# Opening order of a fused attention and expert layer: constants, output weights and a bias add moved

**Profiler page.** One profiled execution on the slowest core, in us unless ns is written; L12 is line 12 of the kernel. 1 busy time (PEld: TensorE's weight loads), 2 busy tenths in 40 slices (PEclk: granted clock), 3 DMA queues, 4 the chain that ended last, 5 costly groups with the idle time before them and its releaser, 6 DMA issues.

```text
span 402.2 us, 13832 instructions
## 1 busy us (share of the span) xinstructions
PE 316.0 (79%) x4010; PEld 256.0 (64%) x4011; DVE 274.0 (68%) x1088; ACT 223.7 (56%) x660; POOL 222.3 (55%) x368
## 2 busy tenths in 40 slices
PE   0489999999999999976303989999999998999200
PEld 0246666666666666655203989999999998999200
DVE  4757999999999999975762344554455554455296
ACT  1358887777777778853002545555555545555140
POOL 4322457777777777667730344555555545455262
PEclk9999999999999999999555899999999999999755
DMA  6943332212222200001112112222122212121296
GB/s 166 297 137 102 119 122 79 71 66 76 83 80 83 80 30 30 29 28 32 46 60 69 46 55 57 59 65 62 59 65 58 62 53 62 57 65 34 73 352 202
DMA packets 40332, 33.91 MB, mean 84 GB/s; under 512 B 5046, under 2 KB 33112, under 8 KB 40288
## 3 DMA queue, kind: packets, MB, share of 16 engines
q1 hardware_dynamic: 35360, 24.65, 21.3%
q0 software_dynamic: 4352, 8.43, 6.0%
q10 hardware_dynamic: 576, 0.26, 0.2%
HBM read 18.02 MB, written 15.83 MB: 84 GB/s over the span
## 4 chain that ended last, share of the span: by engine, by line
PE 33%; POOL 18%; DMA 13%; issue 13%; DVE 8%; ACT 2%; SPq 1%; POOLq 0%; DVEq 0%; ACTq 0%
PE main_scores L667 11%; POOL expert_rows L426 11%; DMA choice_rows<-y_s,dest 10%; PE main_scores L681 10%; PE main_scores L600 3%; POOL rstd L453 3%; PE mixed L641 2%; DVE x_all L882 2%; DVE x_all L878 2%; POOL rstd L446 1%; POOL values L442 1%; POOL x_all L433 1%; DVE y_s L859 1%; DMA yc<-choice_rows 1%; DVE xtT L854 1%
## 5 line engine op out<-in xcount | busy, mean ns | idle before, releaser
L466 POOL DMA_INDIRECT choice_rows<-y_s,dest x72 | 80.0, 1112 | 91.4 <-DVE y_s L859 79.2
L531 ACT ACTIVATE hT<-main_scores,ex_cur 128x128 f32<-128x128 f32 x288 | 82.3, 369 | 78.0 <-PE main_scores L667 66.5
L667 PE MATMUL main_scores<-xtT,ex_cur 128*128 128x128 f32 x576 | 81.9, 286 | 3.4 <-DVE xtT L854 2.3
L737 DVE TENSOR_REDUCE negmax<-max_scores 128x8 bf16<-128x1024 f32 x64 | 77.7, 1213 | 8.4 <-PE max_scores L568 8.2
L681 PE MATMUL main_scores<-w_sb,hT 128*128 x576 | 80.9, 284 | 0.4 <-ACT hT L531 0.4
L667 PEld LDWEIGHTS main_scores<-xtT,ex_cur 128*128 128x128 f32 x576 | 71.4, 195 | 9.6 <-DVE xtT L854 8.0
L426 POOL DMA_INDIRECT expert_rows<-xrow,slot_i x64 | 64.1, 1002 | 16.9 <-issue 16.1
L681 PEld LDWEIGHTS main_scores<-w_sb,hT 128*128 128x128 f32 x576 | 70.5, 193 | 1.7 <-issue 0.6
L849 DVE COPY ex_cur<-ex_sb 128x644 f32 x72 | 35.8, 498 | 51.0 <-issue 35.3
L513 ACT ACTIVATE probs<-main_scores 128x1024 f32<-128x1024 f32 x64 | 62.1, 1022 | 8.4 <-issue 5.0
L600 PE MATMUL main_scores<-qT,kT 32*128 32x512 f32 x256 | 38.4, 667 | 4.3 <-ACT mT L489 3.9
(11 more groups left out here) (132 smaller groups left out, 487.3 us busy)
## 6 DMA issues: line engine op xcount, KB each, us to landing
xt<-expert_rows SPq DMA_DIRECT2D x72, 64.5 KB, 1.8
choice_rows<-zeros SPq DMA_DIRECT2D x16, 256.0 KB, 2.2
yc<-choice_rows SPq DMA_DIRECT2D x16, 256.0 KB, 5.9
ex_sb<-in_L_ffn_W_dram SPq DMA_DIRECT2D x4, 512.0 KB, 5.0
w_sb<-in_L_ffn_W_dram SPq DMA_DIRECT2D x4, 512.0 KB, 4.2
out_dram<-x_all SPq DMA_DIRECT2D x8, 256.0 KB, 3.8
x_all<-in_x_dram SPq DMA_DIRECT2D x5, 384.0 KB, 6.3
ctx_all<-in_ctx_dram SPq DMA_DIRECT2D x5, 384.0 KB, 6.3
```

Of the source, the lines that this page charges most:

```text
L466: nc.gpsimd.indirect_dma_start(y_dram, bass.IndirectOffsetOnAxis(ap=dest[:, v, :], axis=0), y_s[:, v, :], None, bounds_check=last_row, oob ...
L531: last = nc.scalar.activation(hT[:, v % 2, c, :], H_BANK[v % 2][:, c * P:c * P + P], ACT.Gelu, bias=ex_cur[:, v, FF + D + c:FF + D + c + 1])
L667: last = nc.tensor.matmul(H_BANK[v % 2][:, c * P:c * P + P], ex_cur[:, v, c * P:c * P + P], xtT[:, v % 2, :], start=True, stop=True)
L737: V.tensor_reduce(negmax[:, m % 3, 2 * h:2 * h + 2, 0:J], S_ALL[:, :].rearrange("p (g j k) -> p g j k", g=2, j=J), AX.X, ALU.max, negate=T ...
```

**Starting point.**

- median of 3 runs: 400.22 us (400.22 to 404.42)
- the profiled execution, its time: 404.0 us
- the profiled execution, its span: 402.2 us
- busy share: TensorE matmul, VectorE, ScalarE, GpSimd: 79%, 68%, 56%, 55%
- busy of 20 us, from 60 to 80 us: TensorE matmul, VectorE, ScalarE, GpSimd: 18.52, 19.28, 15.65, 15.49 us
- busy of 20 us, from 140 to 160 us: the same: 18.70, 19.62, 16.50, 16.03 us

**Task.**

```python
x = x + tanh(g_xattn[0]) * attention(ctx, ctx, layernorm(x))
x = x + tanh(g_ffn[0]) * experts(layernorm(x))

def attention(values, keys, query, w_out, b_out):   # 16 heads of 8
    energy = einsum('nqhd,nkhd->nhqk', q, k)
    attn = softmax(energy / sqrt(128), axis=3)
    out = einsum('nhql,nlhd->nqhd', attn, v).reshape(N, q_len, 128)
    return out @ w_out.T + b_out
```

**Patch.** On GpSimd, the tables that the first turns need are made first and signal `iota_done` at once; all others are made after GpSimd's work of turn 0. The output weights are reordered on VectorE at the start of turn 0, transposed on TensorE at turn 1 (into banks of `main_scores` in place of `mixed`), and scaled on VectorE at turn 2. The loads of sequences 2 to 7 are issued ahead of those of the gates and the weights. GpSimd's addition of the scaled bias to `x_all`, one in each turn, is gone: TensorE adds the bias inside the projection's accumulation, by a matmul of a one-row tensor of ones with the first row of the bias.

```diff
             load_sequences(0)
+            load_sequences(1)
             sp.dma_start(gates[:, 0:1], g_xattn.partition_broadcast(P)).then_inc(gate_loaded, 16)
...
-            for k in range(1, len(CHUNKS) - 1):
+            for k in range(2, len(CHUNKS) - 1):
                 load_sequences(k)
...
             nc.gpsimd.iota(diff_i[:, :], [[1, P]], base=0, channel_multiplier=-1)
-            nc.gpsimd.iota(ids[:, :, :], [[1, B], [T, 2]], base=0, channel_multiplier=B)
             nc.gpsimd.iota(row_i[:, :], [[0, J]], base=0, channel_multiplier=1)
             nc.gpsimd.iota(lane_i[:, :], [[-1, J]], base=P, channel_multiplier=1)
+            nc.gpsimd.memset(neg_half[:, :], -0.5).then_inc(iota_done, 1)
             nc.gpsimd.memset(negmax[:, :, :, :], 0.0).then_inc(negmax_clear, 1)
...
+            def constants():
...
+                nc.gpsimd.memset(zeros[:, :], 0.0).then_inc(pool_const, 1)
...
-                if x is not None:
-                    if x == 0:
-                        pool.wait_ge(prep_done, 3)
-                    pool.wait_ge(xn_ready, at(x, 1, 1))
-                    nc.gpsimd.tensor_tensor(x_all[:, cols(x)], x_all[:, cols(x)], bias_out[:, :], ALU.add).then_inc(xb_done, 1)
...
+                if t == PREP_AT:
+                    constants()
...
         def _(pe):
             pe.wait_ge(const_done, 1)
-            pe.wait_ge(w_loaded, 64)
-            pe.wait_ge(wout_ordered, 1)
-            nc.tensor.transpose(M0[:, 0:P], wout_p[:, :], ident[:, :]).then_inc(woutT_psum, 1)
-            nc.tensor.transpose(M1[:, 0:E * NF], b1_rows[:, :], ident[0:E * NF, 0:E * NF]).then_inc(b1T_psum, 1)
-            pe.wait_ge(prep_done, 3)
+
+            def prepare():
+
+                pe.wait_ge(w_loaded, 64)
+                pe.wait_ge(wout_ordered, 1)
+                nc.tensor.transpose(E_BANK[0][:, 0:P], wout_p[:, :], ident[:, :]).then_inc(woutT_psum, 1)
+                nc.tensor.transpose(E_BANK[1][:, 0:E * NF], b1_rows[:, :], ident[0:E * NF, 0:E * NF]).then_inc(b1T_psum, 1)
 
             def step(t, n, x, a, m, b, p, q, c, w, r, k, d):
+                if t == PREP_AT + 1:
+                    prepare()
+                if t == PREP_AT + 2:
+                    pe.wait_ge(prep_done, 3)
...
                     pe.wait_ge(aT_ready, at(c, 1, 1))
-                    nc.tensor.matmul(PROJ, aT[:, c % 2, :], woutT[:, :], start=True, stop=True).then_inc(proj_ready, 1)
+                    nc.tensor.matmul(PROJ, one_row[:, :], bias_out[0:1, :], start=True, stop=False)
+                    nc.tensor.matmul(PROJ, aT[:, c % 2, :], woutT[:, :], start=False, stop=True).then_inc(proj_ready, 1)
...
             dve.wait_ge(const_done, 1)
             dve.wait_ge(negmax_clear, 1)
-            dve.wait_ge(tanh_done, 1)
-            dve.wait_ge(w_loaded, 64)
...
+            def order_weights():
+
+                dve.wait_ge(w_loaded, 64)
+                V.tensor_copy(wout_p[:, :].rearrange("p (s g k) -> p s g k", s=2, g=G),
+                              wout_sb[:, :].rearrange("p (g s k) -> p s g k", s=2, g=G)).then_inc(wout_ordered, 1)
+
+            def scale_weights():
+
+                dve.wait_ge(pool_const, 1)
+                V.tensor_scalar(earlier[:, :, :], pair_i[:, :, :], 0.0, None, ALU.is_lt)
+                dve.wait_ge(tanh_done, 1)
+                dve.wait_ge(woutT_psum, 1)
+                V.tensor_scalar(woutT[:, :], E_BANK[0][:, 0:P], tanh_g[:, 0:1], None, ALU.mult).then_inc(prep_done, 1)
+                V.tensor_scalar(bias_out[:, :], bias_out[:, :], tanh_g[:, 0:1], None, ALU.mult).then_inc(prep_done, 1)
+                dve.wait_ge(b1T_psum, 1)
+                V.tensor_copy(ex_sb[:, :, FF + D:ED], E_BANK[1][:, 0:E * NF].rearrange("p (e c) -> p e c", e=E)).then_inc(prep_done, 1)
...
             def step(t, n, x, a, m, b, p, q, c, w, r, k, d):
+                if t == PREP_AT:
+                    order_weights()
+                if t == PREP_AT + 2:
+                    scale_weights()
...
                 if c is not None:
-                    dve.wait_ge(xb_done, at(c, 1, 1))
                     V.tensor_tensor(x_all[:, cols(c)], PROJ, x_all[:, cols(c)], ALU.add).then_inc(x1_done, 1)
```

More of the change, by code:

```diff
@@ L93, in flamingo_layer @@
         neg_half = sb("neg_half", [P, 1])
+        one_row = sb("one_row", [1, P])
         iota8 = sb("iota8", [P, 8])
@@ L214, in flamingo_layer @@
         ln1_stats, ln1_aggr, ln1_var, ln1_rstd, xn_ready = sem("ln1_stats"), sem("ln1_aggr"), sem("ln1_var"), sem("ln1_rstd"), sem("xn_ready")
-        xb_done = sem("xb_done")
         qkT_psum, qkT_ready, values_ready = sem("qkT_psum"), sem("qkT_ready"), sem("values_ready")
@@ L273, in pipeline @@
                 step(t, *[t + k if 0 <= t + k < B else None for k in (N_AT, X_AT, A_AT, M_AT, B_AT, P_AT, Q_AT, C_AT, W_AT, R_AT, K_AT, D_AT)])
+        PREP_AT = 0
         def gone(t, stage):
@@ L398, in _ @@
             nc.gpsimd.iota(diff_i[:, :], [[1, P]], base=0, channel_multiplier=-1)
-            nc.gpsimd.iota(ids[:, :, :], [[1, B], [T, 2]], base=0, channel_multiplier=B)
             nc.gpsimd.iota(row_i[:, :], [[0, J]], base=0, channel_multiplier=1)
             nc.gpsimd.iota(lane_i[:, :], [[-1, J]], base=P, channel_multiplier=1)
+            nc.gpsimd.memset(neg_half[:, :], -0.5).then_inc(iota_done, 1)
             nc.gpsimd.memset(negmax[:, :, :, :], 0.0).then_inc(negmax_clear, 1)
-            nc.gpsimd.iota(pair_i[:, :, :], [[-1, E], [1, E]], base=0, channel_multiplier=0)
@@ L404, in _ @@
[L404 to L418, removed]
+            def constants():
+                for j in range(2):
+                    nc.gpsimd.memset(values[:, :, :, j, :, 16 * (1 - j):16 * (2 - j)], 0.0)
+                    nc.gpsimd.memset(values[:, :, :, j, :, 16 * j + HD:16 * j + 16], 1.0)
+                nc.gpsimd.iota(ids[:, :, :], [[1, B], [T, 2]], base=0, channel_multiplier=B)
+                nc.gpsimd.iota(pair_i[:, :, :], [[-1, E], [1, E]], base=0, channel_multiplier=0)
+                nc.gpsimd.iota(tile_i[:, :], [[1, NT]], base=0, channel_multiplier=0, allow_small_or_imprecise_dtypes=True)
+                nc.gpsimd.iota(pad[:, D:D + 1].bitcast(I32), [[0, 1]], base=K * T, channel_multiplier=1)
+                nc.gpsimd.memset(pad[:, 0:D], 0.0)
+                nc.gpsimd.memset(one_row[:, :], 1.0)
+                nc.gpsimd.memset(every[:, 0, :], 1.0)
+                nc.gpsimd.memset(every[:, 1, :], -1.0)
+                for t in (carry[:, 1, :], carry0[:, :]):
+                    nc.gpsimd.iota(t.rearrange("p (k e) -> p k e", k=2), [[-1, 2], [REGION, E]], base=MID, channel_multiplier=0,
+                                   allow_small_or_imprecise_dtypes=True)
+                nc.gpsimd.memset(zeros[:, :], 0.0).then_inc(pool_const, 1)
@@ L706, in _ @@
             V.tensor_scalar(lane_low[:, :], lane_i[:, :], 31, None, ALU.bitwise_and).then_inc(row_done, 1)
-            V.tensor_scalar(earlier[:, :, :], pair_i[:, :, :], 0.0, None, ALU.is_lt)
             dve.wait_ge(row_done, 2)
```

**Predicted.** The prediction counted the opening's serial chain and the steady turn of 5.2 to 5.5 us, with VectorE busy 96 to 98% and TensorE over 90%. Sum: 400.2 - 3 (opening) + 1.5 (bias matmul) = 398.7 us, range 395.2 to 402.8 us.

**Outcome.** The edit cost 0.78% of the run time.

| | median of runs | ratio to before | 95% interval |
|---|---|---|---|
| before | 402.88 us (30 runs, 400.22 to 404.64) | | |
| after | 405.91 us (30 runs, 403.85 to 408.15) | 1.0078 | 1.0061 to 1.0096 |

What follows compares the result with a forecast made beforehand.

Steps and rivals of the forecast that it cites:

- What the opening gains: Opening's serial chain: first statistics at about 4.0 us, 4 us earlier, less about 1 us at turn 0; gain 3 us.
- What the bias matmul costs in a turn: TensorE in the steady turn: the new bias matmul counted at 0.26 us a turn, lengthening turns without a wait for VectorE.
- In how many turns it costs: Steady turns: 10 of 26 full ones lack the wait for VectorE, costing 2.6 us, counted as 1.5 us after slack.
- The other side: Strongest rival: extra matmul lengthens all 26 turns by 0.26 us, 6.8 us, giving 404 us; slower by over 1%: chance 0.1.
- GpSimd's addition is off the cycle: Steady turn: GpSimd's removed addition was claimed to be off the cycle; no size was given.
- The expert half: Expert half of the kernel: claimed to be as before.
- The base: Whole kernel: the time before the change, taken as 400.2 us, from which the sum starts.

**Why the prediction was wrong.**

The main cause of the measured outcome: the bias addition moved from GpSimd, where it cost nothing, to TensorE, where it lengthens every turn that has a projection. The kernel with the old opening and this matmul alone took 408.89 us where before took 403.88, with turns of 5.37 us in place of 5.17; the kernel with the new opening alone took 399.85 us, with turns of 5.17 us. Over 32 turns the matmul takes 6.3 us by the trace (from 4.16 us ahead, when TensorE starts on the sixth sequence, to 2.09 us behind at GpSimd's last scatter), and the opening gives back 4.2 us of it: 2.1 us slower in these two profiled executions, 3.0 us in the medians of 30 runs.

- **What the opening gains.** Forecast: statistics 4 us earlier, then about 1 us lost to the weights at turn 0, a gain of 3 us. Right in kind. The statistics came 5.0 us earlier (3.00 us against 8.01) and not 4, mainly since the first table took 0.39 us in place of 1.32. The weights landed at 8.3 us, the upper end of the 7.5 to 8.3 us forecast, and VectorE waited 2.84 us for them, as it got there earlier than the 6.5 us assumed. In the trace 3.1 us of gain was left at the fourth sequence (17.81 us against 20.93) and 4.2 us at the sixth; about 1 us of that came with the moment at which TensorE sped up, which the sum didn't have (with the new opening and no bias TensorE sped up later in the trace, and 2.9 us was left). The kernel with the opening alone was faster than before by 4.0 us in the medians and by 3.1 us in the ratio (interval 1.6 to 4.6), so whether the 3 us were too small stays open.
- **What the bias matmul costs in a turn.** Forecast 0.26 us where there is no slack. Measured: 0.20 us for the first, after slack of 0.12 us, and 0.23 us for a second one, in a kernel that issued it twice (turns of 5.60 us in place of 5.37). The size of one was nearly right.
- **In how many turns it costs: the step that failed.** The prediction said "With 10 such turns of the 26 full ones it costs 2.6 us", less for slack, and put 1.5 us. It had taken a turn near 105 us, in which TensorE waited 0.31 us for VectorE, as the sort that most turns are. It was the exception. Of the 22 turns between the 10th and the 32nd sequence before, only three took over 5.4 us (5.46 to 5.52 us), and that turn was one; the median was 5.17 us, and in such a turn TensorE had only 0.12 us of slack (the products that feed VectorE's maxima started 0.39 us after the products ahead of them before, and 0.27 us after them once the change was in). After the change the median is 5.37 us. And the count stopped at the full turns: the six that drain the pipeline have a projection too, and lost 1.40 us. So the term is 6.3 us, 4.85 in the full turns and 1.40 in the drain, and not 1.5.
- **The other side.** The prediction named the right mechanism as its strongest rival, 0.26 us in all 26 turns against a gain of 3 us. By its numbers that was 404 us from 400.2, 3.8 us slower; measured were 3.0 us. Slower by over 1% had a chance of 0.1 and within 1% either way one of 0.7; what came was slower by 0.8%, and at 405.91 us above the range of 395.2 to 402.8 us.
- **GpSimd's addition is off the cycle.** Right. With the new opening the kernel took 399.85 us with the addition and 399.65 us without any bias, with turns of 5.17 us both times.
- **The expert half.** Right: from the last scatter to the end of the span it is 197.3 us both before (402.2 - 204.87) and after (404.3 - 206.96).
- **The base.** Three runs had given 400.22 us for the kernel before; thirty gave 402.88. That alone moves the predicted 398.7 us to about 401.4, still 4.5 us below the result.

The waits of TensorE for VectorE ahead of the products of the maxima, in the kernel before from 60 to 165 us (us in total, times, longest): three, one in each of the three long turns.

```profile
PE max_scores L568 <- DVE negmax L737: 0.9, 3, 0.3
```

A matmul with one row isn't cheap. The Trainium skill, "TensorE: Matmul & The Clock Gate", section "LDWEIGHTS (loading the stationary operand)", says of the operand that is loaded into the array before a product: the time of a weight load goes by the columns, and the number of rows makes no difference. The traces agree: a weight load of the one-row tensor took 184 ns in the median, one of the 128-row `aT` 188 ns, and the matmuls behind them 297 and 326 ns.

**What to carry to other kernels.**

An addition of one row folded into a matmul's accumulation wasn't free here: the matmul with one row took 297 ns where one with 128 took 326 ns, TensorE was on the ring that set the turn, and each turn paid for it. Before moving work from one engine to another, ask which of them sets the turn: GpSimd's 0.46 us a turn was hidden, TensorE's 0.2 us was not. To find how much slack a turn has, take the starts of the same instruction over all turns and look at the median one; a single turn may be the exception. When a change has two parts with opposite effects, measure them apart: here the opening alone is 4.0 us better than before in the medians (by the ratio 1.6 to 4.6).

**What the runs showed of the hardware.**

VectorE's first two tables took 1.32 and 1.24 us before, and 0.39 and 0.32 us after, with the same operands. Before, they ran beside GpSimd's five fills of `values` and `zeros` (3.04 us on), the last of which ended at 4.34 us (3.83 + 0.51), just ahead of the first table's end at 4.44 us:

```profile
3.12 1.32 DVE L700 TENSOR_SCALAR ident<-diff_i 128x128 f32<-128x128 int32 x1 [3.00 <-POOL carry L412]
3.26 1.24 DVE L701 TENSOR_SCALAR ident_b<-diff_i 128x128 bf16<-128x128 int32 x1
...
3.83 0.51 POOL L418 MEMSET zeros<- 128x512 f32 x1
4.42 0.21 DVE L702 TENSOR_SCALAR before<-diff_i 128x128 bf16<-128x128 int32 x1
```

After, only one fill runs beside them, and the first table again ends just behind it (1.39 + 0.42 = 1.81 us, then 1.49 + 0.39 = 1.88):

```profile
1.39 0.42 POOL L405 MEMSET negmax<- 128x384 bf16 x1
```

That the fills held VectorE up is read from these ends; no run took the fills away by themselves. The Trainium skill, "SBUF — State Buffer", section "SBUF: two separate sides", says that GpSimd and some VectorE instructions take one shared pair of ports by an exclusive lock, for the length of an instruction; the end of the table right behind that of the fill fits it. Why the table waited through all five fills, and not only through the one that had started ahead of it, isn't shown.

In the first turns TensorE ran slowly although the granted clock reads 1.00 in every window of 1 us of the kernel before from 10 to 33 us. The eight score matmuls of a sequence, before:

```profile
21.50 2.09 PE L600 MATMUL main_scores<-qT,kT 32*128 32x512 f32 x8
...
27.13 2.09 PE L600 MATMUL main_scores<-qT,kT 32*128 32x512 f32 x8
...
33.10 1.14 PE L600 MATMUL main_scores<-qT,kT 32*128 32x512 f32 x8 [0.17 <-ACT mT L489]
```

The same group took 2.09, 1.39 and 1.14 us after, and 2.09, 2.09 and 1.14 us in the kernel with no bias. The 32 products with the values took 1.94 us before at 30.00 us, under a reading of 1.00, and 1.94 us after at 25.84 us, under a reading of 0.50 (1.2 GHz), where they take 1.08 us later on; so the durations tell the level there, not the reading. From the fourth sequence to the sixth it is 11.60 us before and 10.56 us after, so about 1 us of the opening's 4.2 us in that trace hangs on when TensorE speeds up. The kernel with no bias had the slower start, and 1.2 us less gained at the sixth sequence; its median was no longer for it. Of the four kernels with the new opening three sped up by the second of these groups (1.19 or 1.39 us), of the two with the old one neither (2.09 us). Whether the new opening makes the early speed-up more likely stays open, with one profiled execution of each kernel.
